# Attention and FFN on one core: projections as plain F32 matmuls on whole operands, in place of three F32R products of split operands

## The diff under test

Q, K, V and output projections multiply F32 operands as they are, one matmul for each k tile instead of three. The remainders of x, of the weights and of O are no longer computed, stored or loaded; O is written by VectorE's transpose straight into the operand of the output projection, double-buffered. The weights are still copied to their permuted place by ScalarE.

```diff
-    xt_store = nc.dram_tensor("xt_store", (B, P, 2 * KD, S), F32, kind="Internal").ap()
+    xt_store = nc.dram_tensor("xt_store", (B, P, KD, S), F32, kind="Internal").ap()
-        wq_part = sb("wq_part", [P, 2, KD, 4 * D], F32R)
+        wq = sb("wq", [P, KD, 4 * D], F32)
-        xt_part = sb("xt_part", [P, 2, KD, C], F32R)
+        xt = sb("xt", [P, KD, C], F32)
-        xs = [sb(f"xs{i}", [P, 2, KD, S], F32R) for i in range(2)]
+        xs = [sb(f"xs{i}", [P, KD, S], F32) for i in range(2)]
-        ot_raw = xn[:, 2:4, :]
-        ot_part = xt_part[:, :, :, 0:S]
+        ot = xt[:, :, :].rearrange("p k (i s) -> p i k s", i=2)
...
-            def split_ot(b, c):                      # GpSimd, and its two calls in each step
-                pool.wait_ge(ot_hi, 2 * b + c + 1)
-                nc.gpsimd.tensor_tensor(ot_part[:, 1, c, :], ot_raw[:, c, :], ot_part[:, 0, c, :].bitcast(F32),
-                                        ALU.subtract).then_inc(ot_lo, 1)
-            def split_xt(c):                         # VectorE, once in each chunk
-                for k in range(KD):
-                    dve.wait_ge(xt_hi, KD * c + k + 1)
-                    nc.vector.tensor_tensor(xt_part[:, 1, k, :], xt_ps[k][:], xt_part[:, 0, k, :].bitcast(F32),
-                                            ALU.subtract).then_inc(xt_lo, 1)
-            def split_wq(i):                         # VectorE, in chunks 2 to 5
...
-                if b >= 1:
-                    dve.wait_ge(ot_lo, done - 2)
-                nc.vector.transpose(ot_raw[:, c, :], o_norm[:, :]).then_inc(ot_ready, 1)
+                if b == 0:
+                    dve.wait_ge(xt_stored, 16 * B)
+                if b >= 2:
+                    dve.wait_ge(ot_used, done - 4)
+                nc.vector.transpose(ot[:, b % 2, c, :], o_norm[:, :]).then_inc(ot_ready, 1)
...
-                    nc.scalar.copy(xt_part[:, 0, k, :], xt_ps[k][:]).then_inc(xt_hi, 1)
+                    nc.scalar.copy(xt[:, k, :], xt_ps[k][:]).then_inc(xt_done, 1)
-            def round_ot(b, c):                      # ScalarE, and its two calls in each step
...
-            TERMS = [(a, z, kt) for a, z in ((0, 0), (0, 1), (1, 0)) for kt in range(KD)]
             def project_qk(b, u):
...
-                    for i, (a, z, kt) in enumerate(TERMS):
-                        last = nc.tensor.matmul(misc[:, 1, s * S:(s + 1) * S], wq_part[:, a, kt, col:col + P],
-                                                xs[b % 2][:, z, kt, :], start=(i == 0), stop=(i == len(TERMS) - 1))
+                    for kt in range(KD):
+                        last = nc.tensor.matmul(misc[:, 1, s * S:(s + 1) * S], wq[:, kt, col:col + P],
+                                                xs[b % 2][:, kt, :], start=(kt == 0), stop=(kt == KD - 1))
             def project_v(b):                        # the same change
...
             def project_out(b, c):
-                pe.wait_ge(ot_lo, 2 * b + c + 1)
+                pe.wait_ge(ot_ready, 2 * b + c + 1)
                 for t in range(QT):
-                    for i, (a, z) in enumerate(((0, 0), (0, 1), (1, 0))):
-                        last = nc.tensor.matmul(misc[:, 0, t * D:(t + 1) * D], ot_part[:, z, c, t * P:(t + 1) * P],
-                                                wq_part[:, a, c, 3 * D:4 * D], start=(c == t == i == 0), stop=(c == 1 and i == 2),
-                                                skip_group_check=True)
+                    last = nc.tensor.matmul(misc[:, 0, t * D:(t + 1) * D], ot[:, b % 2, c, t * P:(t + 1) * P],
+                                            wq[:, c, 3 * D:4 * D], start=(c == t == 0), stop=(c == 1),
+                                            skip_group_check=True)
```

More of the change, by code:

```diff
@@ L113, in attention_ffn @@
         wg_cast = [sem(f"wg_cast{i}") for i in range(2)]
-        wl_cast, wq_scaled, wq_hi_done, wq_split = sem("wl_cast"), sem("wq_scaled"), sem("wq_hi_done"), sem("wq_split")
+        wl_cast, wq_scaled, wq_done = sem("wl_cast"), sem("wq_scaled"), sem("wq_done")
         const_step, consts = sem("const_step"), sem("consts")
         stats_step, stats_done, eps_added, rstd_done, xn_done = sem("stats_step"), sem("stats_done"), sem("eps_added"), sem("rstd_done"), sem("xn_done")
-        xt_ready, xt_hi, x8_done, xt_lo, xt_stored = sem("xt_ready"), sem("xt_hi"), sem("x8_done"), sem("xt_lo"), sem("xt_stored")
+        xt_ready, x8_done, xt_done, xt_stored = sem("xt_ready"), sem("x8_done"), sem("xt_done"), sem("xt_stored")
         gate_ready, up_ready, gelu_done, act_done = sem("gate_ready"), sem("up_ready"), sem("gelu_done"), sem("act_done")
@@ L135, in attention_ffn @@
         den_done, o_norm_done = sem("den_done"), sem("o_norm_done")
-        ot_ready, ot_hi, ot_lo, ot_used = sem("ot_ready"), sem("ot_hi"), sem("ot_lo"), sem("ot_used")
+        ot_ready, ot_used = sem("ot_ready"), sem("ot_used")
         y_copied, y_done = sem("y_copied"), sem("y_done")
@@ L189, in store_xt @@
             def store_xt(c):
-                sp.wait_ge(xt_lo, KD * (c + 1))
+                sp.wait_ge(xt_done, KD * (c + 1))
                 for i in range(C // S):
                     sp.dma_start(xt_store[bass.ds(c * (C // S) + i, 1)].rearrange("b p k s -> (b p) k s"),
-                                 xt_part[:, :, :, i * S:(i + 1) * S].rearrange("p a k s -> p (a k) s").bitcast(F32)
-                                 ).then_inc(xt_stored, 16)
+                                 xt[:, :, i * S:(i + 1) * S]).then_inc(xt_stored, 16)
             store_xt(0)
@@ L221, in load_xs @@
                     sp.wait_ge(xt_stored, 16 * B)
-                sp.dma_start(xs[b % 2][:, :, :, :].rearrange("p a k s -> p (a k) s").bitcast(F32),
-                             xt_store[b]).then_inc(xs_in[b % 2], 16)
+                sp.dma_start(xs[b % 2][:, :, :], xt_store[b]).then_inc(xs_in[b % 2], 16)
             def fill_stack(b, g):
@@ L346, in _ @@
                     mask(s - 2, 5)
-                if has(s - 3):
-                    split_ot(s - 3, 1)
                 if s >= 1 and has(s + 1):
@@ L360, in _ @@
                     mask(s - 1, 4)
-                if has(s - 2):
-                    split_ot(s - 2, 0)
                 if has(s):
@@ L422, in _ @@
             aggregate(1)
-            def split_wq(i):
[L425 to L430, removed]
             def step(c, has_next, has_stats):
@@ L437, in step @@
                     nc.vector.tensor_tensor(act8[:, j, :], up_ps[j % 2][:], gate[:, j % 2, :], ALU.mult, saturate=False).then_inc(act_done, 1)
-                    if c == 0 and j == 0:
-                        split_xt(0)
                     if has_next and j % 2 == 0:
@@ L444, in step @@
                         find_stats(c + 2, i)
-                if has_next:
-                    split_xt(c + 1)
                 if has_stats:
                     aggregate(c + 2)
-                if 2 <= c <= 5:
-                    split_wq(c - 2)
             def round_qk(b, g):
@@ L560, in step @@
                         for k in range(KD):
-                            last = nc.scalar.copy(by_row(wq_part[:, 0, k, cols], c - 2), by_head(w_raw[:, k, cols], c - 2))
-                        last.then_inc(wq_hi_done, 1)
+                            last = nc.scalar.copy(by_row(wq[:, k, cols], c - 2), by_head(w_raw[:, k, cols], c - 2))
+                        last.then_inc(wq_done, 1)
                 if has_next:
@@ L596, in exponent @@
                 nc.scalar.activation(arena[:, n, :, :], exp_ps, ACT.Exp).then_inc(exp_done, 1)
-            def round_ot(b, c):
[L599 to L605, removed]
             def copy_y(b):
@@ L624, in _ @@
                     exponent(s - 1, 1)
-                if has(s - 3):
-                    round_ot(s - 3, 1)
                 if s >= 1 and has(s + 1):
@@ L636, in _ @@
                     negate_max(s, 0)
-                if has(s - 2):
-                    round_ot(s - 2, 0)
                 if has(s - 1):
@@ L655, in transpose_x @@
                     if c >= 1:
-                        pe.wait_ge(xt_lo, KD * (c - 1) + k + 1)
+                        pe.wait_ge(xt_done, KD * (c - 1) + k + 1)
                     for i in range(CT):
@@ L726, in project_v @@
                 for t in range(QT):
-                    for i, (a, z, kt) in enumerate(TERMS):
-                        last = nc.tensor.matmul(misc[:, 0, t * D:(t + 1) * D], xs[b % 2][:, z, kt, t * P:(t + 1) * P],
-                                                wq_part[:, a, kt, 2 * D:3 * D], start=(i == 0), stop=(i == len(TERMS) - 1))
+                    for kt in range(KD):
+                        last = nc.tensor.matmul(misc[:, 0, t * D:(t + 1) * D], xs[b % 2][:, kt, t * P:(t + 1) * P],
+                                                wq[:, kt, 2 * D:3 * D], start=(kt == 0), stop=(kt == KD - 1))
                 last.then_inc(v_ready, 1)
@@ L733, in first_batches @@
                 if b == 0:
-                    pe.wait_ge(wq_split, 4)
```

(1 more changed line is left out.)

## The computation

```python
xn = layernorm(x)                                   # x: (16, 256, 256) f32
qkv = xn @ w_qkv                                    # f32, 16 heads of 16
attn = softmax(where(causal, q / 4 @ k.T, -1e10))   # f32
a = (attn @ v).reshape(16, 256, 256) @ w_out        # f32
f = fp8(gelu(fp8(xn) @ fp8(wg[0])) * (fp8(xn) @ fp8(wg[1]))) @ fp8(w_linear)   # bf16 results
out = x + a + f
```

## The kernel as it stood

| what | value |
|---|---|
| time, median of 2 runs | 391.61 us (388.15 to 395.07) |
| profiled execution: its time, its span | 388.55 us, 386.8 us |
| busy, share of span: TensorE, VectorE, ScalarE, GpSimd | 89%, 83%, 57%, 50% |
| mean granted TensorE clock | 0.984 |
| chain of work that ended last | TensorE 57%, VectorE 31%, ScalarE 5% |
| one step of attention between repeats of the chain (236.45 to 252.04 us) | 15.59 us |
| VectorE rounding of Q and K (L456), mean of 32 | 785 ns |
| TensorE idle before L757, released by VectorE L475 | 15.6 us in 17 waits |
| TensorE idle before L689 (up matmul), released by VectorE L437 | 5.5 us in 9 waits |

### Profiler output for the unedited kernel

How to read it: one execution, slowest core, us unless ns; L and a number is a source line. 1 busy time by engine, 2 the same in 40 slices (tenths; PEclk the granted TensorE clock), 3 DMA queues, 4 the chain that set the end, 5 groups by cost and what they waited for, 6 DMA issues and landing times.

```text
span 386.8 us, 9903 instructions
## 1 busy us (share of the span) xinstructions
PE 343.6 (89%) x3498; PEld 256.6 (66%) x3498; DVE 319.8 (83%) x1372; ACT 222.2 (57%) x352; POOL 191.7 (50%) x220
## 2 busy tenths in 40 slices
PE   6598999998989789999898898998988989887784
PEld 6254455447474568788787787787877878774563
DVE  5878688876726777999999999999999999999932
ACT  0785666764645174765575665645666556464751
POOL 2212530333231244654855847658458476585475
PEclk9999999999999998999999999999999999998988
DMA  6977734660727133615617437155173362441002
GB/s 213 356 272 192 209 110 119 163 226 1 242 86 273 56 102 121 219 51 174 207 49 241 124 127 244 68 185 188 59 248 117 135 215 78 152 141 53 31 30 81
DMA packets 46553, 57.59 MB, mean 149 GB/s; under 512 B 2664, under 2 KB 39080, under 8 KB 46504
## 3 DMA queue, kind: packets, MB, share of 16 engines
q1 hardware_dynamic: 46504, 56.96, 45.4%
HBM read 16.78 MB, written 12.58 MB: 76 GB/s over the span
## 4 chain that ended last, share of the span: by engine, by line
PE 57%; DVE 31%; ACT 5%; issue 3%; POOL 1%; DMA 1%; POOLq 0%; DVEq 0%; ACTq 0%
DVE masked L475 13%; PE ps L721 12%; PE ps L794 8%; PE ps L709 7%; PE ps L757 7%; PE ps L775 6%; DVE qk_part L456 4%; PE ps L689 4%; PE ps L682 4%; DVE act L437 4%; DVE o_norm L492 3%; PE ps L811 3%; PE ps L658 2%; DVE xn L484 2%; PE ps L728 2%
## 5 line engine op out<-in xcount | busy, mean ns | idle before, releaser
L475 DVE CUSTOM_DVE_ANT_0 masked<-ps,causal 128x256 bf16<-128x256 f32 (+1 forms) x512 | 147.3, 350 | 10.7 <-PE ps L757 9.2
L596 ACT ACTIVATE arena<-ps 128x1024 f32<-128x1024 f32 x96 | 98.5, 1026 | 81.5 <-PE ps L775 81.3
L332 POOL TENSOR_SCALAR_AFFINE_SELECT arena<-arena 128x512 f32<-128x512 f32 (+1 forms) x96 | 74.2, 793 | 74.5 <-ACT arena L596 74.3
L757 PE MATMUL ps<-stack 63*128 63x256 f32 (+1 forms) x512 | 49.0, 290 | 15.6 <-DVE row_max L475 15.6
L775 PE MATMUL ps<-stack 64*128 64x256 f32 (+1 forms) x512 | 52.6, 305 | 4.2 <-ACT arena L596 4.1
L721 PE MATMUL ps<-xs,wq_part 128*128 128x256 f32 x384 | 53.5, 289 | 2.1 <-DVE wq_part L428 0.7
L437 DVE TENSOR_TENSOR act<-ps,gate 128x512 fp8e4<-128x512 f32 x64 | 43.0, 685 | 13.6 <-ACT gate L545 12.0
L794 PE MATMUL ps<-arena,v_aug 128*32 128x256 f32 (+1 forms) x1024 | 50.4, 339 | 0.9 <-DVE xn L484 0.9
L721 PEld LDWEIGHTS ps<-xs,wq_part 128*128 128x128 f32 x384 | 48.7, 193 | 3.5 <-DVE wq_part L428 1.0
L757 PEld LDWEIGHTS ps<-stack 63*128 63x128 f32 x512 | 36.6, 188 | 21.6 <-DVE row_max L475 16.8
L775 PEld LDWEIGHTS ps<-stack 64*128 64x128 f32 x512 | 36.7, 189 | 17.9 <-issue 7.4
(11 more groups left out here) (53 smaller groups left out, 436.8 us busy)
## 6 DMA issues: line engine op xcount, KB each, us to landing
stack<-qk_part SPq DMA_DIRECT2D x96, 256.0 KB, 2.8
xt_store<-xt_part SPq DMA_DIRECT2D x16, 512.0 KB, 4.4
xs<-xt_store SPq DMA_DIRECT2D x16, 512.0 KB, 4.2
out_dram<-w_raw SPq DMA_DIRECT2D x16, 256.0 KB, 4.2
xres<-in_L_attn_x_dram SPq DMA_DIRECT2D x7, 512.0 KB, 6.3
arena<-in_L_ffn_w_gating_dram SPq DMA_DIRECT2D x2, 1024.0 KB, 9.4
stack<-zeros SPq DMA_DIRECT2D x4, 512.0 KB, 7.5
arena<-in_L_ffn_w_linear_dram SPq DMA_DIRECT2D x1, 1024.0 KB, 13.6
```

The lines of the kernel that those rows point to most:

```text
L332: nc.gpsimd.affine_select(diag, diag, pattern=[[0, 1024 // width], [1, P]], compare_op=ALU.is_ge, fill=0.0, base=0, channel_multiplier=-1) ...
L475: last = nc.vector.tensor_tensor_reduce(masked[:, place, i * width:(i + 1) * width], max_ps[:, place, i * width:(i + 1) * width], causal[: ...
L596: nc.scalar.activation(arena[:, n, :, :], exp_ps, ACT.Exp).then_inc(exp_done, 1)
L757: last = nc.tensor.matmul(max_ps[:, (2 * unit + u) % 3, i * width:(i + 1) * width], st[rows, j0 + i, 0, qt * P:(qt + 1) * P], st[rows, j0 ...
```

## Measured

Slower: a run takes 0.78% more time than it did.

The changed kernel is slightly slower: 393.81 us in the median against 391.05 us, ratio 1.0078, 95% interval 1.0052 to 1.0104. The profiled execution took 394.56 us, its span is 392.8 us; that of the kernel before was 388.55 us, near the fast end of its runs, so the two traces lie 6.0 us apart and the medians 2.8 us. One of the 28 executions of the changed kernel was slow, 463.92 us at a mean granted clock of 0.749 where the others show 0.974 to 0.987, and the ratio leaves it out.

The account below looks back on a forecast made before the run. The prediction took the attention stage to be bound by a chain alternating between VectorE and TensorE, both nearly full. It summed 391.6 + 10 - 4 - 3 - 2 to about 392.6 and predicted 392 us, between 384 and 401.

Parts of the forecast that it names:

- longer TensorE work: Attention stage: four F32 matmuls replace twelve F32R products per Q and K half, plus 0.35 us, twice a step; plus 10 us.
- given back: Savings set against the longer matmuls: 4 us from GpSimd's remainders of O, 3 us in the FFN, 2 us at the end.
- the FFN: VectorE loses two remainders of 686 ns in each FFN chunk; TensorE's waits may show 3 us in all.
- the end: At the kernel's end the last outputs skip the rounding and the remainder: minus 2 us.
- The price of an F32 matmul: Read from the product with V: 0.22 us for a 256-column record, 0.44 us a matmul, against 0.35 for three F32R products.
- the V projection and the other output half: Attention step: both fall where TensorE waits for VectorE about a microsecond anyway, so their longer matmuls add nothing.
- The relief of VectorE: Attention step: GpSimd's two 736 ns remainders of O no longer run beside VectorE's rounding; 0.3 us a step, minus 4 us.
- The forecast's way to slower: TensorE sole limit, 1.4 us more each step, wait for VectorE kept: 22 us on, 5 off; slower by over 2%: 0.26.
- time taken from GpSimd does not show by itself: Attention stage: the chain alternates between VectorE and TensorE, so time taken from ScalarE or GpSimd does not by itself show.

## Afterwards

### Why the prediction was right

The forecast was 392 us, no change within 2%, as the difference of two large terms: about +10 us of longer TensorE work and -9 us given back. The outcome is 393.81 us against 391.05. The main cause is TensorE: with F32 matmuls its projections take 7.30 us of a step (one batch through the attention pipeline) instead of 6.05, its work alone fills the step of 15.70 us, and much of the time that leaving out the splits frees on VectorE can no longer show. With the splits gone but three F32R products kept, the step was 14.60 us and the kernel took 374.78 us.

That the sum came out so near is partly luck, since its misses cancel. Ten steady steps grew by 1.1 us, where the forecast's 0.7 less 0.3 us a step makes 4; the FFN and the end gave 0.6 us between the traces instead of 5; and the ramp of the pipeline, which the forecast left out, cost 4.7 us.

The two terms, taken apart by the runs (step of the steady pipeline, median time; the splits are the rounding, the remainders and their stores and loads):

| | splits kept | splits gone |
|---|---|---|
| three F32R products | 15.59 us, 391.83 us | 14.60 us, 374.78 us |
| one F32 matmul | 16.33 us, 402.08 us | 15.70 us, 393.81 us |

(The last entry comes from runs beside which the kernel before took 391.05 us.) The terms don't add freely: the F32 matmuls cost 10.25 us while the splits are kept and 393.81 - 374.78 = 19.0 us once they are gone, because TensorE's waits for VectorE then no longer cover part of them.

- The price of an F32 matmul, read off the product with V as 0.44 us against 0.35 us for three F32R products, was right: four took 1.73 us, 0.43 us each. One F32R product took 1.41 / 12 = 0.118 us, so an F32 matmul costs 3.7 of them, and three were cheaper than one. The Trainium skill, "FP8 and Floating Point Precision", section "TensorE Precision Notes", has true FP32 as four passes through the array; the trace comes near that, with 3.7 F32R products.
- That 0.7 us a step of it would lie on the chain, 10 us in all, was right: with the matmuls alone changed the step grew by 0.74 us and the time by 402.08 - 391.83 = 10.25 us. In it the output projection on the chain, which the forecast left at 0.91 us, took 1.06 us. That the V projection and the other output half would stay hidden in TensorE's waits held there, but not in the changed kernel, whose chain has them with 1.92 and 0.86 us.
- The total given back, 9 us, was near: 402.08 - 393.81 = 8.3 us, or 7.0 us by the ratios 1.0257 and 1.0078 to the kernel before. Its parts were mis-sized. The relief of VectorE was put at 0.3 us a step. It was 16.33 - 15.70 = 0.63 us beside F32 matmuls and 15.59 - 14.60 = 0.99 us beside F32R products, and in both TensorE was full, so VectorE's own relief is at least that. With GpSimd's remainder of O alone left out, the kernel before fell to 377.1 us. The reason forecast, GpSimd's operations beside VectorE's, was the right one; its size, read only from the rounding of Q and K, left out the normalization of O, which took 0.99 to 1.00 us in the chain where it takes 0.42 undisturbed.
- The FFN was to give 3 us and gave 1.0 between the traces: VectorE's lost remainders shortened it, while the two early Q and K projections on its chain grew from 1.70 and 1.69 to 2.01 and 1.99 us. The end was to give 2 us; its stretch, which also holds longer projections, took 0.4 us more.
- The ramp of the pipeline was not priced. It costs 4.7 us of the 6.0 between the traces: ten projections at about 0.31 us more each, and the lower granted clock under two of them rather than one. How the clock falls there differs from run to run, and was not tried by itself. With the matmuls alone changed the granted clock stayed at 1.00 through the ramp, and the ramp took 49.7 us against 48.1 before and 52.8 after. The 3 us between that run and the changed kernel answer to the two lowered projections, (3.61 - 1.93) + (2.94 - 1.93) = 2.7 us; this share is read from durations only.
- The forecast's way to slower, 409 us, had TensorE as the sole limit with its waits for VectorE kept. Half of it came true: TensorE is busy 20.00 of 20 us. But with the splits gone VectorE's work left the chain and the waits went, so the 1.25 us that TensorE's projections grew made the step only 0.11 us longer.
- The forecast also said that time taken from GpSimd does not show by itself, and gave it 4 us by way of VectorE. That step was wrong: leaving out nothing but its remainder of O made the kernel before 14.7 us faster, since VectorE's operations had waited for it. The Trainium skill, "SBUF — State Buffer", section "Who interferes with whom", says that a VectorE cast in a 2-port mode, or an operation with two SBUF inputs, and a GpSimd operation that reads SBUF block each other wholly, whoever starts second waiting. The traces of the kernels before and after agree: three operations of VectorE, two casts and a product of two SBUF inputs, each started behind GpSimd's, ended 0.28 to 0.29 us after it. No row names the mode of the casts.

What stays open is what share the blocking and the shifted order have in the 0.99 us (without the remainder GpSimd's other operations run earlier and overlap VectorE's less); leaving out the remainder does both.

### What to carry to other kernels

Count products and passes before merging them: an F32 matmul that replaces three F32R products took 0.43 us for 0.35 us, and that was known from another F32 matmul in the same trace. Leaving out work beside a full engine is worth what the next full engine leaves of it, here 0.63 us a step beside F32 matmuls and 0.99 us beside the cheaper F32R products, so price both terms apart and then together. An elementwise operation on GpSimd isn't free because GpSimd idles: two of 736 ns cost a VectorE at 97% about 1 us of each step.

### What the runs showed of the hardware that was not expected

A GpSimd operation of 0.74 us, off the steady steps' chain and on an engine half idle, cost the program 391.83 - 377.1 = 14.7 us in 32 executions, nearly half a microsecond each: VectorE's operation of 0.42 us took up to 0.99 us beside it.

The scatter of the times goes with the mean granted clock. The changed kernel took 391.9 us in the median of its 6 runs at 0.987, 393.6 us at 0.983 (7 runs) and 396.2 us at 0.974 (2 runs); the kernel before took 388.55 us at 0.984, 391.33 us at 0.975 and 393.9 us at 0.966. At a like clock the change thus costs some 4 to 5 us rather than 2.8 (393.6 against 388.55 us at 0.983 and 0.984, 395.34 against 391.33 us at 0.975), by few runs, and its clock was the higher one: 0.983 in the median, against 0.975 in the seven runs beside the experiments. So by these runs the clock hides part of the loss; it doesn't make it.
